# All filter taps on VectorE, and second blocks of the key products gathered by GpSimd, in the gated delta rule of a decoder

## The edit

- All 64 tap steps go to VectorE; the products on ScalarE, their additions on GpSimd and the last sum of both parts are gone.
- The key products leave PSUM unmasked by ScalarE; P is copied by ScalarE, in two half-height copies that take only the diagonal 64x64 blocks, into a tile cleared in the stage before. VectorE's two masks are gone.
- GpSimd gathers the second blocks of KU; ScalarE keeps those of T.
- The betas are projected after six of the ten projections, and the roots of beta are taken in the projection stage. Each half of a turned input has a semaphore of its own.
- Own key products and the masks of k and q are spread over levels 3 to 5 of the prefix.
- The branches are turned between the state passes of the own tiles, in two banks; the states' increments lie beside u in other banks.

```diff
-                do(pool.memset(S[:, :, :, :], 0.0))
+                do(pool.memset(S[:, :, :, :], 0.0), lag=1)
+                do(pool.memset(W_pre[:, :, :], 0.0), lag=1)
+                do(pool.memset(O4[:, :, 2, :], 0.0), lag=1)
+                pool.wait_ge(ident_in, 16)
+                do(pool.tensor_copy(T_pre[:, :, :].rearrange("p t (h n) -> p (t h) n", h=H), rows(ident[:, :], NB * H)))
...
-                pe.wait_ge(turns[0].ready, 2)
-                pe.wait_ge(conv_in, 16 * len(conv_loads))
-                betas(0, xpT)
+                turns[0].wait(pe)
...
-                pe.wait_ge(turns[1].ready, 2)
-                betas(1, xT)
+                turns[1].wait(pe)
                 for i in range(n_pre, len(jobs)):
+                    if i == betas_at:
+                        pe.wait_ge(conv_in, 16 * len(conv_loads))
+                        betas(0, xpT)
+                        betas(1, xT)
...
-                take_beta(0)
                 act.wait_ge(conv_in, 16 * len(conv_loads))
                 take(0)
                 take(1)
                 turns[1].act(act, do)
-                take(2)
-                take(3)
+                for i in range(2, betas_at):
+                    take(i)
+                take_beta(0)
                 take_beta(1)
                 table_for(act, do, ACT.Silu)
-                for i in range(n_pre, len(jobs)):
+                for i in range(betas_at, len(jobs)):
                     take(i)
-                    if i == n_pre + 3:
+                    if i == n_pre + 4:
                         act.wait_ge(tails, 1)
                         do(act.activation(rawq[:, :, 0:KQ - 1], PS[:, 6, 0:ND * H].rearrange("p (o k) -> p o k", o=ND)[:, :, 0:KQ - 1], ACT.Copy), tails_c)
-                    silu(i - n_pre)
-                for i in range(len(jobs) - n_pre, len(jobs)):
-                    silu(i)
+                    silu(2 * (i - betas_at))
+                    silu(2 * (i - betas_at) + 1)
+                silu(len(jobs) - 2)
+                silu(len(jobs) - 1)
...
                                convd if k == KQ - 2 else None, lag=1)
                 turns[0].dve(dve, do)
+                turns[1].dve(dve, do)
                 dve.wait_ge(conv_in, 16 * len(conv_loads))
                 conv(0)
-                turns[1].dve(dve, do)
                 conv(2)
                 conv(4)
                 dve.wait_ge(tanh_b, 2)
                 do(dve.tensor_scalar(beta[:, :, :], beta[:, :, :], 0.5, 0.5, ALU.mult, ALU.add))
+                flat = beta[:, :, :].rearrange("p t h -> p (t h)")
+                v, y, w, tmp = (ss[:, 1, i, :] for i in range(4))
+                do(dve.tensor_scalar(v, flat, 1e-30, None, ALU.max))
+                rsqrt(dve, do, y, v, w, tmp)
+                do(dve.tensor_tensor(root[:, :, :].rearrange("p t h -> p (t h)"), y, flat, ALU.mult), lag=1)
                 conv(6)
                 dve.wait_ge(tails_c, 1)
                 conv(8)
...
-    taps = [(w, c, k, kk, wt) for w, kk, k0, wt in ((0, KL, 0, localw), (1, KM, PT, midw)) for k in range(k0, kk) for c in range(ND)]
+    taps = [(w, c, k, kk, wt) for w, kk, wt in ((0, KL, localw), (1, KM, midw)) for k in range(kk) for c in range(ND)]
...
+    def dS_of(t):
+        return PS[:, t % 2, 0:D] if t < NB else PS[:, (2, 3, 0, 1)[t - NB], D:2 * D]
...
-            def products_of(own, with_q, made):
-                pe.wait_ge(bk_c, of_pair(own, NJ - 1))
-                pe.wait_ge(bn_own if own else bn_c, NJ)
-                pe.wait_ge(vt_c, of_pair(own, NJ - 1))
-                for j in range(NJ):
+            def products_of(own, with_q, made, pairs_):
+                for j in pairs_:
+                    pe.wait_ge(bk_c, of_pair(own, j))
+                    pe.wait_ge(bn_own if own else bn_c, j + 1)
+                    pe.wait_ge(vt_c, of_pair(own, j))
...
             def turn_branch(b):
+                if b < 2:
+                    pe.wait_ge(br_r, 1)
+                else:
+                    pe.wait_ge(btc, b - 1)
                 for w in range(2):
                     for c in range(ND):
-                        m = pe.transpose(PS[:, NB + b, (w * ND + c) * P:(w * ND + c + 1) * P], branch[:, w, c, b * P:(b + 1) * P], ident[:, :])
+                        m = pe.transpose(PS[:, NB + b % 2, (w * ND + c) * P:(w * ND + c + 1) * P], branch[:, w, c, b * P:(b + 1) * P], ident[:, :])
                 m.then_inc(bt, 1)
             turn_qk(0)
             turn_v(0)
             turn_qk(1)
             turn_back(0)
-            products_of(0, False, gp)
+            products_of(0, False, gp, range(NJ))
             turn_v(1)
             for n in range(NL):
                 for j in range(NJ):
...
                 if n == 2:
                     turn_back(1)
                 if n == 3:
-                    products_of(1, False, gp)
-                if n == 4:
-                    products_of(1, True, kqm)
+                    products_of(1, False, gp, range(NJ))
+                if n > 3:
+                    products_of(1, True, kqm, (n - 4,))
                 for j in range(NJ):
                     corrections(0, n, j)
             pe.wait_ge(am, NJ)
...
                 if n > 1:
                     state(n - 2)
             turn_all(1)
-            pe.wait_ge(br_r, 1)
-            pe.wait_ge(ucl, 2 * NB)
-            for b in range(NB):
-                turn_branch(b)
             values(1)
             start_u(NB)
             start_u(NB + 1)
             pe.wait_ge(wcp, NT)
-            pe.wait_ge(btc, NB)
             for b, t in enumerate(passes(1)):
                 less_wS(t)
                 if b + 2 < NB:
...
                 if t + 1 < NT:
                     state(t)
                 outputs(t)
+                if b < 2:
+                    turn_branch(2 * b)
+                    turn_branch(2 * b + 1)
         @block.scalar
         def _(act):
             do = Steps(act, act_step, counts)
-            left = iter([(k, c) for k in range(PT) for c in range(ND)])
-            def product(n):
-                for _ in range(n):
-                    job = next(left, None)
-                    if job is None:
-                        return
-                    k, c = job
-                    if k > 1:
-                        act.wait_ge(taps_p, ND * (k - 2) + c + 1)
-                    do(act.activation((prod if k else early)[:, c, :], window(c, k, KM), ACT.Copy, scale=midw[:, c, k:k + 1]), prod_r, lag=1)
...
-            def take_KU(own, n, j):
-                if n or own:
-                    act.wait_ge(pp, of_level(own, n - 1, j))
-                act.wait_ge(ku_m, of_pair(own, j))
-                do(seconds(KUsec[:, j, :], all_heads(KU, own, j), LEVELS[n + 1]), ku_r, lag=1)
...
+            def take_kk(own, j):
+                act.wait_ge(gp, of_pair(own, j))
+                for k in range(2):
+                    do(act.activation(by_parity(all_heads(KU, own, j), k), kk_of(own, j, k), ACT.Copy), ku_m, lag=1)
+            def take_P(own, n, j):
+                act.wait_ge(pp, of_level(own, n, j))
+                for k in range(2):
+                    r, c = head_rows(k), slice(k * DH, (k + 1) * DH)
+                    do(act.activation(u_duo(own, j)[r].rearrange("p t (a n) -> p t a n", a=2)[:, :, :, c],
+                                      PS[r, NB * own + 2 * j + 1, :].rearrange("p (t a n) -> p t a n", t=2, a=2)[:, :, :, c], ACT.Copy), pc if k else None, lag=1)
...
+            def take_branch(b):
+                act.wait_ge(bt, b + 1)
+                do(act.activation(O4[:, b, 0:2, :].rearrange("p w n -> p (w n)"), PS[:, NB + b % 2, :], ACT.Copy), btc, lag=1)
+            def take_o(b):
+                act.wait_ge(om, b + 1)
+                do(act.activation(O4[:, b, 2, :], PS[:, 6 + b % 2, 0:D], ACT.Copy), ocp)
...
+            for j in range(NJ):
+                take_kk(0, j)
+                take_T(0, 0, j)
...
-            for j in range(NJ):
-                take_KU(0, 0, j)
-                take_T(0, 0, j)
             for n in range(NL):
-                last = n == NL - 1
                 if n:
                     for j in range(NJ):
                         take_T(0, n, j)
                 for j in range(NJ):
-                    take_KU(int(last), (n + 1) % NL, j)
+                    take_P(0, n, j)
                     take_U(0, n, j)
-                    if n > 2:
-                        product(1)
                 if n == 2:
                     take_back(1)
+                if n == 3:
+                    for j in range(NJ):
+                        take_kk(1, j)
             for n in range(NL):
                 for j in range(NJ):
                     take_T(1, n, j)
                 for j in range(NJ):
-                    if n < NL - 1:
-                        take_KU(1, n + 1, j)
+                    take_P(1, n, j)
                     take_U(1, n, j)
-                    product(1)
...
                 if n > 1:
```

(169 more changed lines are left out.)

45 lines of the change are left out of this document (11 added, 34 removed).

## The computation

```python
def dw_causal_conv(x, w):                 # w: (D, 7) and (D, 25)
    y = zeros_like(x)
    for t in range(K):
        y = y + xp[:, t:t + L, :] * w[:, t]
def delta_rule_chunkwise(q, k, v, beta):
    q = l2norm(q); k = l2norm(k)
    v = v * beta[..., None]; kb = k * beta[..., None]
    T = -einsum('bhnid,bhnjd->bhnij', kbc, kc)
    T = where(tri_strict, T, 0.0)
    for i in range(1, c):
        T[..., i, :i] += einsum('bhnj,bhnji->bhni', T[..., i, :], T[..., :, :i])
    T = T + eye(c)
    u = T @ vc;  w = T @ kbc
    # per chunk: attn = where(mask_incl, q_i k_i^T, 0)
    #   u_i = u_i - w_i S;  o_i = q_i S + attn u_i;  S = S + k_i^T u_i
```

## Where the time went without the edit

| what | value |
|---|---|
| time, median of 3 runs | 518.75 us (518.43 to 518.87) |
| the profiled execution's own time | 518.41 us |
| its span, slowest core | 516.6 us (cores 513.3 to 516.6) |
| TensorE busy | 412.0 us (80%) |
| VectorE busy | 330.8 us (64%) |
| ScalarE busy | 241.3 us (47%) |
| GpSimd busy | 78.1 us (15%) |
| projection and short convolutions | 0 to 49 us |
| recurrence, levels, features | 49 to 191 us |
| ScalarE tap products (L800) | 28, 19.9 us |
| GpSimd tap additions (L942) | 26, 35.1 us |
| VectorE tap steps (L970, L972) | 36, 35.7 us |
| VectorE masked copies of key products (L1008) | 8, 5.2 us |
| VectorE masked copies of P (L1020) | 24, 16.5 us |
| ScalarE gathers of KU (L827, out of KU) | 24, 15.1 us |
| GpSimd branch products (L948, L949) | 8, 8.0 us |

### One profiled run, no edit

One profiled execution on the slowest core, in us unless ns is written; L12 is line 12 of the kernel. 1 busy time (PEld: TensorE's weight loads), 2 busy tenths in 40 slices (PEclk: granted clock), 3 DMA queues, 4 the chain that ended last, 5 costly groups with the idle time before them and its releaser, 6 DMA issues.

```text
span 516.6 us, 7241 instructions; the slowest of 8 cores (513.3 to 516.6 us)
## 1 busy us (share of the span) xinstructions
PE 412.0 (80%) x2393; PEld 328.1 (64%) x2393; DVE 330.8 (64%) x836; ACT 241.3 (47%) x635; POOL 78.1 (15%) x80
## 2 busy tenths in 40 slices
PE   2994779798875949996889888888999987896750
PEld 2552678788765833685468636767888876785520
DVE  0268696597899685446485898846550534468567
ACT  1356568467874522423557665312222354891200
POOL 3002107136572740000100000000000000000000
PEclk9988699799999988897879999999999989799585
DMA  8720000000000405662300013310000000000001
GB/s 179 186 94 1 1 1 1 0 2 3 1 0 4 161 1 135 175 112 71 104 1 1 1 30 134 113 51 1 2 0 1 0 2 0 2 0 1 1 0 41
DMA packets 23237, 20.83 MB, mean 40 GB/s; under 512 B 10667, under 2 KB 21688, under 8 KB 22688
## 3 DMA queue, kind: packets, MB, share of 16 engines
q1 hardware_dynamic: 23072, 20.36, 13.8%
q0 software_dynamic: 128, 0.02, 0.3%
HBM read 19.81 MB, written 0.56 MB: 39 GB/s over the span
## 4 chain that ended last, share of the span: by engine, by line
PE 32%; DVE 13%; ACT 6%; issue 3%; ACTq 0%; DVEq 0%
PE PS L1973 5%; PE PS L1980 5%; PE PS L1501 4%; PE PS L1483 3%; PE PS L2061 2%; ACT sc L1511 2%; PE PS L1937 2%; PE PS L2438 2%; DVE sc L1547 1%; PE PS L2053 1%; PE PS L294 1%; PE PS L1614 1%; PE PS L1492 1%; PE PS L1776 1%; PE PS L1951 1%
## 5 line engine op out<-in xcount | busy, mean ns | idle before, releaser
L942 POOL TENSOR_TENSOR ywo<-ywo 128x512 f32<-128x512 f32 x26 | 35.1, 1363 | 36.8 <-ACT ywo L800 36.8
L1973 PE MATMUL PS<-bias,bk 128*128 128x256 f32 x128 | 32.8, 381 | 1.5 <-ACT bias L300 1.5
L1980 PE MATMUL PS<-bv,xvw 128*128 128x256 f32 x128 | 32.5, 379 | 0.0
L2014 ACT ACTIVATE xvw<-PS 128x256 f32<-128x256 f32 x32 | 12.3, 384 | 40.8 <-PE PS L1973 40.8
L2330 POOL TENSOR_TENSOR resid<-xa,bet 128x512 f32<-128x512 f32 x2 | 2.5, 1266 | 176.0 <-DVE xa L255 176.0
L1511 ACT ACTIVATE sc<-PS,minus_max,rq 128x78 f32<-128x78 f32 x64 | 25.7, 430 | 5.4 <-DVE minus_max L1540 5.3
L1973 PEld LDWEIGHTS PS<-bias,bk 128*128 128x128 f32 x128 | 24.0, 190 | 5.1 <-ACT bias L300 2.0
L468 DVE SCALAR_TENSOR_TENSOR acckv<-rawkv,convw,acckv 128x512 f32<-128x512 f32 x24 | 16.3, 745 | 16.5 <-ACT acckv L436 16.5
L1980 PEld LDWEIGHTS PS<-bv,xvw 128*128 128x128 f32 x128 | 24.3, 190 | 3.4
L800 ACT ACTIVATE ywo<-ywq,midw 128x512 f32<-128x512 f32 x28 | 19.9, 720 | 1.8 <-POOL ywo L942 1.7
L1501 PE MATMUL PS<-xvw,pT 128*128 128x256 f32 x80 | 20.4, 410 | 0.2 <-ACT pT L1519 0.2
(11 more groups left out here) (449 smaller groups left out, 1075.8 us busy)
## 6 DMA issues: line engine op xcount, KB each, us to landing
bk<-in_L_xattn_Wkv SPq DMA_DIRECT2D x1, 2048.0 KB
bv<-in_L_attn_k SPq DMA_DIRECT2D x1, 2048.0 KB, 12.6
bk<-in_L_attn_kT SPq DMA_DIRECT2D x1, 2048.0 KB, 8.6
bv<-in_L_attn_v SPq DMA_DIRECT2D x1, 2048.0 KB, 9.9
bias<-biasrow SPq DMA_DIRECT2D x16, 77.0 KB, 3.1
ywq<-in_L_ffn_w1T SPq DMA_DIRECT2D x1, 1024.0 KB, 5.7
ywo<-in_L_ffn_w2T SPq DMA_DIRECT2D x1, 1024.0 KB, 8.2
ywq<-in_L_xattn_Wq SPq DMA_DIRECT2D x1, 1024.0 KB, 6.5
```

Of the source, the lines that this page charges most:

```text
L942: do(pool.tensor_tensor(early[:, c, :], early[:, c, :], prod[:, c, :], ALU.add), taps_p, lag=1)
L1973: m = pe.matmul(PS[:, 4 + k % 2, 0:W], bk[:, c, n * P:(n + 1) * P], xsT[:, c, half * W:(half + 1) * W], start=c == 0, stop=c == ND - 1)
L1980: m = pe.matmul(PS[:, 6 * half + i, 0:D], gl[:, k % 3, i * P:(i + 1) * P], bv[:, n, :], start=n == 0, stop=n == BC - 1)
```

## Timing with the edit

New time over old: 0.9738, so faster.

The changed kernel takes 504.36 us (median of 4, 503.64 to 506.81) against 518.59 us before: a ratio of 0.9738, 95% interval 0.9702 to 0.9775. That is 14.2 us off, where 11 to 12 us were forecast; the time lies in the stated range.

A forecast was written before the change was run, and what follows sets the result against it. VectorE was taken to pace the own levels, with TensorE's 5.6 us a level the floor after the change. The stage gains summed to 11 to 12 us off: 507.5 us, between 503 and 513.5, chance 0.92 faster.

The forecast's parts named there:

- Projection, 3 to 4 us off: Projection stage: betas moved behind other prefix and key products start convolutions about 3 us earlier, less about 2 for the roots.
- the wait of 4.51 us for ScalarE's copies: Projection stage: VectorE's wait before the third group of six taps; most of the 4.51 us was to close.
- Opening, 2 us off: Opening of the recurrence stage: the roots leave it; squares they held up were ready only at 51.8; about 2 us off.
- Prefix levels, at most 1 us off: Prefix levels: eight masks (5.2 us) leave VectorE, but ScalarE must copy first; 1 us off at most.
- Own levels, 4 us off: Own levels of the inverse: from 7.4 to about 6.4 us a level, TensorE's 5.6 us the floor; 4 us over four levels.
- End, 1 to 2 us off: End: wait and branch turning leave; most returns through nine taps and GpSimd's sixteen products after the first output; 1 to 2 us off.
- The 3.83 us wait and the 2.89 us of branch turning: End of the kernel before: both stood ahead of the values and were to go from there, most of it coming back.
- The way to the other side, 521 us: Every gather stretches a tap, 64 taps at 1.05 us each, levels at 7.4 us or above, branches late; slower had chance 0.05.

## Review

### Why the prediction was right, and where its steps failed

The kernel went from 518.59 to 504.36 us, 14.2 us off, where 11 to 12 us were forecast. The main cause is the own levels of the inverse, 6.7 us of it, and there the end of GpSimd's 26 tap additions: with these additions alone taken out of the kernel before, its own levels fell from 48.12 to 41.22 us, which is what the change reaches (41.38), and the kernel to 0.9876 of its time, about 6.4 us. With 18 idle additions put on GpSimd in the changed kernel, its own levels took 10.2 us more. VectorE sets the pace there, and two tap steps on two SBUF tiles took 1.40 us ahead of the additions and 2.85 us beside them (1059 ns a step averaged over all 20, 746 ns without the additions). The other half of the same cause is that VectorE had to be given room for the 28 taps that GpSimd and ScalarE no longer do: with the copies of P (the product made in each level) back on VectorE, the changed kernel took 520.4 us, and nothing was left of the gain. The rest of the gain is the prefix levels, 4.3 us, and the projection stage, 3.5 us; the end gives 1.6 us back.

The Trainium skill, "SBUF — State Buffer", section "Who interferes with whom", says that a VectorE instruction with two SBUF inputs contends with a GpSimd instruction that reads SBUF, and that one with at most one SBUF input, outside the two-port modes, doesn't; it names tensor_scalar among the operations that can enter such a mode. The traces agree: without the additions the taps fall from 1059 to 746 ns, while the copies out of PSUM stay at 686 and 688 ns. The first step of a filter chunk, a tensor_scalar with one SBUF input, took 1.49 us beside an addition and 0.48 us without; that it ran in a two-port mode is not shown by any trace.

- **Projection, 3 to 4 us off: the size right (3.5), one of its steps wrong.** Moving the beta product behind six projections let the short convolutions begin 3.3 us earlier on the median core (18.1 instead of 21.4 us), which is nearly the whole gain. The product was 3.54 us long; the 2.91 us that the prediction took for it are 13 of its 16 instructions. The step that missed is that the wait of 4.51 us for ScalarE's copies would mostly close: on the slowest core 3.54 us of it are left and on the others 0.8 to 3.1, and the roots' 1.9 us stand in the same gap. No run took this part alone, so the cause is read from the trace.
- **Opening, 2 us off: wrong (0.1).** The forecast took the roots out of the opening and booked the 2 us by which they had held up the sums of the squares. The step that failed is that the first level waits for what the roots hold back. The key products did come early, by 4.0 us even: 7.9 us into the stage instead of 11.9 (54.89 less 46.95, and 60.97 less 49.08). The roots had taken 4.7 us there, beside GpSimd's copies of the identity, and take 1.9 us in their new place. But ScalarE now copies the key products and gathers T ahead of its copy of the own k, and TensorE, in its order, stood 6.04 us for that copy ahead of the first level. The clock granted to it was 0.60 of full speed on average from 64.48 to 68 us, where the first level starts.
- **Prefix levels, at most 1 us off: wrong (4.3).** The step that failed is that only VectorE's masks of the key products (5.2 us) were counted as what slows these levels; the order of its work was overlooked. The fourth and fifth level took 10.5 and 10.7 us on the slowest core (the fifth 8.0 on the faster four, at a higher clock) because VectorE stood 2.52 and 3.96 us for the own key products and then masked them, in one piece, ahead of the growths; they take 7.4 and 6.1 us now. With that preparation put back in one piece, the changed kernel's prefix levels took 43.98 us instead of 39.36. Part of it is the clock: in the kernel before, four cores ran these levels in 42.3 us and four in about 45. The slowest core, one of the latter, shows 0.50 of full clock from 96 to 102 us, after TensorE had waited 1.29 and 1.80 us; the faster four had the same two waits.
- **Own levels, 4 us off: the mechanism right, its size too small (6.7).** The forecast saw that the additions stretch the taps and that five taps alone take 3.40 us. The term that was mis-sized is the pace of a level: 5.3 us of work for VectorE and something for contention with the gathers were put at 6.4 us; the last four levels took 5.8 us on average (23.3 us from 121.57 to 144.83), against 7.4 before. The gathers cost little: on ScalarE instead, the own levels took 40.66 us, 0.7 less for all six.
- **End, 1 to 2 us off: wrong (1.6 longer).** The forecast named GpSimd's products as what takes the gain back and then kept a gain all the same. The 3.83 us wait and the 2.89 us of branch turning did go from ahead of the values. But the branches are now turned after the first output, and the chain of 16 products begins 11.4 us after the last level instead of 7.3; it is 2.6 us shorter than before, so 1.5 us remain, near the 1.6 measured. No run put the turning back, so this is read from the traces. TensorE's new stall of 5.17 us isn't the cause: with the third state summed ahead of the first tile's features it was gone, and the kernel took 504.35 and 504.39 us, the time of the changed kernel.
- **The way to the other side, 521 us, by gathers that stretch every tap to 1.05 us:** it didn't come. The 25-tap steps took 746 ns on average with GpSimd's gathers moved to ScalarE and 816 ns with them in place.

The sum came out near because misses cancel: the levels gave 6.0 us more than booked (3.3 and 2.7), the opening and the end 5.0 us less (1.9 and 3.1). That is luck: four of the five stages missed by 1.9 to 3.3 us.

The range held the time, 3.1 us below the 507.5 us forecast. What stays open is the projection stage's own share, how much of the opening's 6.04 us another order of ScalarE would give back, and what the end would take with the branches turned sooner; none was tried.

### What to carry to other kernels

Work given to an idle GpSimd isn't free where VectorE sets the pace: price it by VectorE's instruction with and without the neighbour (here two taps took 2.85 us beside additions and 1.40 us ahead of them), and look first for work that ScalarE can take out of PSUM instead. Where an engine's in-order program holds one block that waits on a late input, spread the block over the stages before looking for faster instructions. When work moves behind an output, follow the longest serial chain that starts from it, here GpSimd's 16 products, before booking a gain.

### What the hardware showed that I had not expected

- Eighteen idle GpSimd additions in the changed kernel's own levels cost 10.2 us, 0.57 us each, though nothing in these levels waits for their results: three quarters of a tap's own 0.746 us. This holds what TensorE lost to a lower clock behind its longer waits.
- A short wait of TensorE can cost more than its length, and not on every core. In the kernel with the idle additions, after 2.81 us of standing, 4.05 us ran at a granted clock of 0.60. In the kernel before, four cores ran the prefix levels in 42.3 us and four in about 45, with the same program and the same waits of 1.29 and 1.80 us.
- Steps on small tiles are stretched too: a root step of 128x32 took 0.52 us beside GpSimd's copies of the identity and 0.18 us with GpSimd silent. No run took these copies away alone.
